# The h layer in row halves: x split in its natural layout, six half-height products, weights spread once

**Profiler page.** The page is one execution under the profiler, slowest core; times in us unless marked ns, Lnnn a source line. Parts: engine busy times, 40 slices in busy tenths (PEclk is TensorE's granted clock), DMA queues, the critical chain, the costliest instruction groups (busy, mean ns, idle before and its releaser), DMA issues.

```text
span 181.6 us, 3977 instructions
## 1 busy us (share of the span) xinstructions
PE 166.4 (92%) x1548; PEld 147.6 (81%) x1548; DVE 132.8 (73%) x330; ACT 81.5 (45%) x171; POOL 53.9 (30%) x51
## 2 busy tenths in 40 slices
PE   6799997899969567799999999999999999999993
PEld 6689785787957456587888989999999999999992
DVE  2688149979999999944868657787776777775563
ACT  3585199949899919271335222211223222121120
POOL 4315026020237765620244143122522211220000
PEclk9955599669999999999999999999999999999999
DMA  4699993228332111500000601144011111111104
GB/s 91 158 316 286 208 270 99 61 60 287 79 105 61 58 58 18 217 4 4 0 0 0 231 0 63 58 148 174 28 58 58 61 60 60 58 57 62 58 2 171
DMA packets 8097, 17.46 MB, mean 96 GB/s; under 512 B 1032, under 2 KB 1808, under 8 KB 7568
## 3 DMA queue, kind: packets, MB, share of 16 engines
q1 hardware_dynamic: 7488, 16.67, 29.7%
q10 hardware_dynamic: 592, 0.55, 1.3%
HBM read 13.02 MB, written 4.19 MB: 95 GB/s over the span
## 4 chain that ended last, share of the span: by engine, by line
PE 70%; DVE 21%; issue 3%; DMA 3%; ACT 1%; SPq 0%; DVEq 0%
PE bank L1000 31%; DVE xg L511 8%; PE bank L968 7%; PE bank L877 6%; PE bank L911 4%; PE bank L818 4%; DVE ysum L544 3%; PE bank L834 3%; DMA xn<-in_x 3%; PE bank L808 3%; DVE wg_up L520 2%; PE bank L795 2%; PE bank L810 2%; DVE wg_low L520 2%; PE bank L887 2%
## 5 line engine op out<-in xcount | busy, mean ns | idle before, releaser
L470 ACT ACTIVATE g<-top 128x1 f32<-128x1 f32 x16 | 4.7, 295 | 55.7 <-DVE top L717 55.7
L382 ACT ACTIVATE hact<-bank,h_bias 128x512 f32<-128x512 f32 x32 | 20.5, 682 | 8.3 <-PE bank L810 8.1
L511 DVE TENSOR_TENSOR xg<-xn,xg 64x1024 fp32r<-64x1024 f32 x16 | 21.5, 1343 | 2.0 <-ACT xg L335 1.5
L1000 PE MATMUL bank<-mxh,x1h 128*128 128x392 f32 (+1 forms) x64 | 20.6, 322 | 0.0
L834 PEld LDWEIGHTS bank<-small,hact 128*64 128x64 f32 x512 | 17.0, 143 | 4.4 <-issue 4.2
L1000 PE MATMUL bank<-mxh,wb_h 128*128 128x392 f32 (+1 forms) x64 | 20.5, 321 | 0.0
L808 PE MATMUL bank<-xg,wg_up 128*128 128x512 f32 x32 | 15.7, 491 | 4.9 <-DVE xg L511 2.8
L1000 PE MATMUL bank<-mxl,wb_h 128*128 128x392 f32 (+1 forms) x64 | 19.9, 311 | 0.0
L1000 PE MATMUL bank<-mxl,x1h 128*128 128x392 f32 (+1 forms) x64 | 19.9, 311 | 0.0
L1000 PE MATMUL bank<-mxh,wb_l 128*128 128x392 f32 (+1 forms) x64 | 19.9, 311 | 0.0
L1000 PE MATMUL bank<-mxh,x1l 128*128 128x392 f32 (+1 forms) x64 | 19.9, 310 | 0.0
(11 more groups left out here) (139 smaller groups left out, 387.7 us busy)
## 6 DMA issues: line engine op xcount, KB each, us to landing
xn<-in_x SPq DMA_DIRECT2D x16, 256.0 KB, 3.5
out<-wbase SPq DMA_DIRECT2D x15, 256.0 KB, 2.0
xt<-in_x_t SPq DMA_DIRECT2D x2, 1024.0 KB, 5.1
w_nat<-in_x_t SPq DMA_DIRECT2D x2, 1024.0 KB, 4.9
wbase<-in_W_base SPq DMA_DIRECT2D x4, 256.0 KB, 6.0
w_nat<-in_W SPq DMA_DIRECT2D x4, 256.0 KB, 9.8
xt<-in_dft SPq DMA_DIRECT2D x1, 512.0 KB, 4.3
b_t<-in_B SPq DMA_DIRECT2D x2, 256.0 KB, 7.6
```

Of the source, the lines that this page charges most:

```text
L382: a.activation(hact[:, t % 3, j, :], bank_a[j][:, :], ACT.Gelu, bias=h_bias[:, 2 * t + j:2 * t + j + 1]).then_inc(h_ready, 1)
L511: v.tensor_tensor(xg[t % 3][HP:P, :, :], xn[:, t % 3, :, :], xg[t % 3][0:HP, :, :].bitcast(fp32), ALU.subtract).then_inc(xl_ready, 1)
L1000: last = mm(slots[t % 3][h][:, 0:(NX0, NX1)[h]], lhs[grp % 2][:, k, n * P:(n + 1) * P], rhs[:, k, half_x[h]], start=(k == 0 and part == 0) ...
```

**Old kernel.**

| what | before |
| --- | --- |
| time, median of 3 runs | 182.89 us (182.51 to 184.79) |
| profiled execution | 183.68 us, span 181.6 us |
| PE (TensorE) busy | 166.4 us (92%) |
| DVE (VectorE) busy | 132.8 us (73%) |
| ACT (ScalarE) busy | 81.5 us (45%) |
| POOL (GpSimd) busy | 53.9 us (30%) |
| chain that ended last, shares of the span | L511 8%, L818 4% |
| DMA from 10 to 20 us | 281 GB/s |

**Reference program.**

```python
def _L0_cond_ref(x, session_ids, channel_counts, seq_lens, W_sess, b_sess, W2, b2):
    xm = x * cmask[:, :, None]
    W = W_sess[session_ids]
    b = b_sess[session_ids]
    h = jnp.einsum('bct,bch->bht', xm, W) + b[:, :, None]
    h = jax.nn.gelu(h, approximate=False)
    out = jnp.einsum('bht,hs->bst', h, W2) + b2[None, :, None]
    return out * tmask[:, None, :]

# _L0_ffn_ref: logits = flat @ Wr.T; top 2 of 4 experts, softmax gates;
# mid = einsum('tf,erf->ter', flat, A); delta = sum_e gates * (mid @ B^T) * SCALE
x = x + _L0_ffn_ref(_L0_cond_ref(...), L0_ffn_A, L0_ffn_B, L0_ffn_Wr)
x = x + _L1_ffn_ref(_L1_cond_ref(x, ...), ...)
```

**Change tried.** x is loaded as 128 rows x 512 and split in two tiles of the same shape, high and low, with four buffers. h is three products (high weights by high x, low weights by high x, high weights by low x) for the upper and the lower 64 rows of each tile, into two pairs of banks used in turn. The spread weights of all 16 tiles are kept, in five sets of 2, 2, 4, 4 and 4 tiles, written straight from the gathered bank by ScalarE (the lower half of the first set by VectorE). The kept rows are written to memory and read back with each row repeated 32 times; b2 is applied when mid is saved. The products g and wb come later, two banks serve y, there are more warm-up products at the start, and the last transpose of the second stage stands elsewhere.

```diff
     LANG_BIAS, SCALE0, SCALE1, NEG = 5.0, 4.0, 2.0, -3.0e38
-    WARM_UP, KEEP_UP = 9, 2
-    PER_BANK = 7
+    WARM_UP, KEEP_WARM = 16, 4
...
+    SETS = ((0, 2), (2, 4), (4, 8), (8, 12), (12, 16))
     FOLD = D // 2
     EARLY = 2 * GT
 
-    x_groups = x.rearrange("(g j b) c t -> (b c) g j t", j=2, b=QB // 2)
+    x_tiles = x.rearrange("(g b) c t -> (b c) g t", b=QB)
+    kept_rows = nc.dram_tensor("kept_rows", (QB, NT, NM), fp32, kind="Internal").ap()
...
-        w_dup = sb("w_dup", [P, 2, 2, GT, H])
-        zero_rows = w_dup[HP:P, 1, :, :, :].rearrange("p j n h -> p (j n h)")
-        wg_up = sb("wg_up", [P, 2, 2, GT, 2, H], f32r)
-        wg_low = sb("wg_low", [P, 2, 2, GT, 2, H], f32r)
+        wg = sb("wg", [P, NT, 2, 2, H], f32r)
...
+        xn = sb("xn", [P, 4, T])
+        xh = sb("xh", [P, 4, T], f32r)
+        xl = sb("xl", [P, 4, T], f32r)
         hact = sb("hact", [P, 3, 2, T])
-        spot = hact[:, 1:3, :, :].rearrange("p a j t -> p (a j t)")
         ysum = sb("ysum", [P, 3, NC, QB, C])
         mid = sb("mid", [P, NT, NM])
...
-        bank_m1 = (bank[6], bank[5])
+        bank_a, bank_y, bank_mid = (bank[0:2], bank[2:4]), bank[4:6], bank[6]
+        bank_gather, bank_wb, bank_g_t, bank_m2 = bank[7], bank[7], bank[7], bank[4]
+        bank_m1 = bank[2:4]
         slots = [(bank[0], bank[1]), (bank[2], bank[3]), (bank[4], bank[5])]
-        bank_gh, bank_x, bank_hbias = bank[6], bank[7], bank[5]
-
-        GATHER_AT = {1: 1, 4: 2, 7: 3}
-        DOUBLE_UP_AT = {2: 1, 5: 2, 8: 3}
-        SPREAD_LOW_AT = {2: 1, 5: 2, 8: 3}
-        SPREAD_UP_AT = {3: 1, 6: 2, 9: 3}
-        WB_AT = {5: 0, 6: 1, 7: 2, 8: 3}
-        rest_banks = [(bank[2 + n], range(n * PER_BANK, min(NT, (n + 1) * PER_BANK))) for n in range(3)]
+        bank_gh, bank_x, bank_hbias, bank_kept = bank[6], bank[7], bank[6], bank[6]
+
+        GATHER_AT = {0: 1, 2: 2, 6: 3, 8: 4}
+        G_AT = 4
+        WB_AT = {9: 0, 10: 1, 11: 2, 12: 3}
 
         block = ctx.enter_context(nc.Block())
 
...
             def load_x(t):
 
-                if t >= 3:
-                    sp.wait_ge(xl_ready, t - 2)
-                sp.dma_start(xn[:, t % 3, :, :], x_groups[:, t, :, :]).then_inc(x_in[t % 3], 16)
+                if t >= 4:
+                    sp.wait_ge(xl_ready, t - 3)
+                sp.dma_start(xn[:, t % 4, :], x_tiles[:, t, :]).then_inc(x_in[t % 4], 16)
 
...
             sp.dma_start(id_b[:, :], ids).then_inc(ids_in, 16)
-            load_x(0)
-            sp.wait_ge(x_in[0], 16)
             load_x(1)
+            load_x(2)
+            sp.wait_ge(x_in[1], 16)
+            sp.dma_start(enc[:, :], enc_in_).then_inc(enc_in, 16)
+            load_x(3)
+            load_x(4)
             sp.dma_start(dft_sb, dft).then_inc(dft_in, 16)
-            load_x(2)
-            sp.dma_start(enc[:, :], enc_in_).then_inc(enc_in, 16)
-            sp.dma_start(b1_t[:, :, :], b1_in_).then_inc(b1_in, 16)
+            sp.wait_ge(kept_saved, 1)
+            sp.dma_start(kept_rows.rearrange("b t n -> t b n"), kept[:, :]).then_inc(kept_out, 16)
+            load_x(5)
+            sp.wait_ge(kept_out, 16)
+            for b in range(QB):
+                sp.dma_start(mid[b * C:(b + 1) * C, :, :], kept_rows[b, :, :].partition_broadcast(C)).then_inc(kept_in, 16)
+            sp.dma_start(ax[:, :, :], ax_in_).then_inc(ax_in, 16)
+            load_x(6)
+            sp.dma_start(b0_t[:, :], b0_in_).then_inc(b0_in, 16)
             for k in range(NC):
                 load_rows(wbase, wbase_in_, k, wbase_in)
-            load_x(3)
-            sp.dma_start(ax[:, :, :], ax_in_).then_inc(ax_in, 16)
-            sp.dma_start(b0_t[:, :], b0_in_).then_inc(b0_in, 16)
-            load_x(4)
+            load_x(7)
+            sp.dma_start(b1_t[:, :, :], b1_in_).then_inc(b1_in, 16)
+            load_x(8)
             for k in range(NC):
                 load_rows(w_nat, w_in_, k, w_in)
-            load_x(5)
+            load_x(9)
             sp.dma_start(bias_b[:, :], b_base.partition_broadcast(P)).then_inc(bias_in, 16)
-            for t in range(6, NT):
+            for t in range(10, NT):
                 load_x(t)
-                if t == 9:
+                if t == 11:
                     load_group(0)
             for g in range(1, NG - 1):
...
+                low_part(w_l[:, k, :], w_nat[:, k, :], w_h[:, k, :], (wh_ready, k + 1), wl_ready)
+            for k in range(2):
+                low_part(w_l[:, k + 2, :], w_nat[:, k + 2, :], w_h[:, k + 2, :], (wh_ready, k + 3), wl_ready)
                 low_part(wb_l[:, k, :], wbase[:, k, :], wb_h[:, k, :], (wbh_ready, k + 1), wbl_ready)
-            for k in range(NC):
-                low_part(w_l[:, k, :], w_nat[:, k, :], w_h[:, k, :], (wh_ready, k + 1), wl_ready)
+            for k in range(2, NC):
+                low_part(wb_l[:, k, :], wbase[:, k, :], wb_h[:, k, :], (wbh_ready, k + 1), wbl_ready)
             gate_l0(0)
             low_part(mxl[:, :, 0:L1C], ax[:, :, :], mxh[:, :, 0:L1C], (axh_ready, 1), axl_ready)
             gate_l0(1)
...
         def _(act):
             a = nc.scalar
...
             def split_x(t):
 
-                act.wait_ge(x_in[t % 3], 16 * (t // 3 + 1))
-                a.activation(xg[t % 3][0:HP, :, :], xn[:, t % 3, :, :], ACT.Copy).then_inc(xh_ready, 1)
-
-            def double_low(k):
+                act.wait_ge(x_in[t % 4], 16 * (t // 4 + 1))
+                if t >= 4:
+                    act.wait_ge(a_done, 2 * (t - 3))
+                a.activation(xh[:, t % 4, :], xn[:, t % 4, :], ACT.Copy).then_inc(xh_ready, 1)
+
+            def spread_first():
+
+                act.wait_ge(gather_done, 1)
+                first, end = SETS[0]
+                for b in range(2):
+                    a.activation(wg[0:HP, first:end, :, b, :].rearrange("p n a h -> p (n a) h"),
+                                 bank_gather[0:HP, 0:(end - first) * 2 * H].rearrange("p (n h) -> p n h", h=H), ACT.Copy,
+                                 scale=pair[0:HP, b:b + 1]).then_inc(spread_top, 1)
+
+            def spread(k):
 
                 act.wait_ge(gather_done, k + 1)
-                if k >= 1:
-                    act.wait_ge(low_ready, 2 * k)
-                    act.wait_ge(up_ready, 2 * k)
-                else:
-                    act.wait_ge(zero_low, 1)
-                got = bank_gather[:, :].rearrange("p (n a h) -> p n a h", n=GT, a=2)
-                for j in range(2):
-                    a.activation(w_dup[0:HP, 1, j, :, :], got[j * HP:(j + 1) * HP, :, 1, :], ACT.Copy).then_inc(wdup_ready, 1)
-
-            def double_up(k, j):
-
-                got = bank_gather[:, :].rearrange("p (n a h) -> p n a h", n=GT, a=2)
-                for half in range(2):
-                    a.activation(w_dup[half * HP:(half + 1) * HP, 0, j, :, :], got[j * HP:(j + 1) * HP, :, 0, :],
-                                 ACT.Copy).then_inc(wdup_ready, 1)
+                first, end = SETS[k]
+                for b in range(2):
+                    a.activation(wg[:, first:end, :, b, :].rearrange("p n a h -> p (n a) h"),
+                                 bank_gather[:, 0:(end - first) * 2 * H].rearrange("p (n h) -> p n h", h=H), ACT.Copy,
+                                 scale=pair[:, b:b + 1]).then_inc(spread_ready, 1)
...
-            def save_rest(n):
-
-                act.wait_ge(rest_done, n + 1)
-                rest, tiles = rest_banks[n]
-                a.activation(mid[:, tiles.start:tiles.stop, :].rearrange("p n m -> p (n m)"), rest[:, 0:len(tiles) * NM], ACT.Copy,
-                             scale=b2_col).then_inc(rest_saved, 1)
 
...
-                    elif t == 1 and j == 0:
-                        act.wait_ge(rest_done, 3)
-                    a.activation(hact[:, t % 3, j, :], bank_a[j][:, :], ACT.Gelu,
+                    a.activation(hact[:, t % 3, j, :], bank_a[t % 2][j][:, :], ACT.Gelu,
...
 
             split_x(0)
-            double_low(0)
-            act.wait_ge(kept_done, 1)
-            a.activation(kept[:, :], bank[7][0:NB, 0:NM], ACT.Copy).then_inc(kept_saved, 1)
-            double_up(0, 0)
-            double_up(0, 1)
+            split_x(1)
+            spread_first()
             act.wait_ge(hbias_done, 1)
             for k in range(2):
                 a.activation(h_bias[k * H:(k + 1) * H, :], bank_hbias[k * H:(k + 1) * H, k:NB:2], ACT.Copy).then_inc(hbias_saved, 1)
-            split_x(1)
-            save_rest(0)
+            split_x(2)
             act.wait_ge(hbias_saved, 2)
             for t in range(NT):
                 gelu(t)
-                if t + 2 < NT:
-                    split_x(t + 2)
                 if t == 0:
-                    save_rest(1)
-                    save_rest(2)
+                    act.wait_ge(kept_done, 1)
+                    a.activation(kept[:, :], bank_kept[0:NB, NB:NB + NM], ACT.Copy).then_inc(kept_saved, 1)
+                if t + 3 < NT:
+                    split_x(t + 3)
+                if t == G_AT:
```

(233 more changed lines are left out.)

127 lines of the change are left out of this document (55 added, 72 removed).

**Effect.** Run time went down by 10.5%.

The changed kernel takes 162.69 us, the median of 10 runs (161.79 to 164.34), beside 183.16 us (180.45 to 184.96) for the kernel before on the same chip. The ratio is 0.895 with a 95% interval of 0.8905 to 0.9. The profiled execution took 164.41 us with a span of 162.1 us, 19.5 us less than the span before. The ratio leaves slow executions out, and both profiled ones are slow for their kernel (before 183.68 us at a mean granted clock of 0.944; after 164.41 us at 0.989, where nine of twelve executions had 0.997 or more), so the gain is taken by the ratio: near 19 us of 182.

A forecast was written before the change was run, and what follows sets the result against it. First-stage tiles at 3.0 us, with ScalarE to watch: 9.5 us start, 48 us tiles, 2 us tail, 5 us low clock end it near 64.5 us, 16.8 us sooner; plus a few tenths, less one for waits: 166.5 us, range 160 to 173.5.

The forecast's parts named there:

- VectorE sets the pace before: First stage of the kernel before: from about 25 us the chain of waits runs through VectorE, split of x 1.37 us a tile.
- saving of 11 us of split work: First stage, VectorE: split of x as 128 x 512 needs about 0.69 us, half of before; 11 us over 16 tiles.
- VectorE's 2.7 us a tile after the change: First stage: with the split halved and the spreads moved away, VectorE has near 2.7 us of work a tile.
- The small products for the kept part cost 7 us that the change removes: First stage, before 25 us: products putting the kept part on the rows, 4% of the span, about 7 us, go.
- ScalarE becomes the engine to watch: First stage after the change: GELUs and split 2.0 us a tile on ScalarE, with spreads and weight splits near 3.0 us.
- y at 0.93 us: First stage, TensorE at full clock: the products for y take 0.93 us a tile.
- 3.0 us a tile: First stage after the change: pace taken for the tiles, with ScalarE near 3.0 us and TensorE with gathers near 3.
- h costs three or six products of 0.23 us: First stage, TensorE: h takes three products of 0.23 us a tile if the row halves run together, six if not.
- Start 9.5 us, tiles 48 us, tail 2 us, 5 us for a low clock: 64.5 us: First stage summed: it ends near 64.5 us instead of 81.3 us, 16.8 us less; the low clock is early on.
- The second stage and the end: a few tenths: Behind the first stage: the work stays, and the shorter end adds a gain of a few tenths of a us.
- The 1 us set aside for new waits: Whole kernel: 1 us of the forecast gain given back for waits the change might add.
- The way to a slower kernel: First stage: halves not overlapping, half clock throughout, 5.6 us a tile, 203 us in all; slower by over 2% has 0.03.

**Why the prediction was right, and where its steps missed.**

The forecast was 166.5 us, the measured time 162.69 us, and the gain near 19 us of 182 by the ratio (0.895).

The main cause is that VectorE, which set the pace of the first stage's tiles, was relieved of about 1 us of work a tile. Two runs from opposite sides show it. The changed kernel with VectorE's split of x in two 64-row halves and the weight spreads back on VectorE took 174.29 us in place of 162.69 us, and its tiles went at 3.93 us again, like before (3.92 us; 3.25 us with the change). The kernel before with three other parts of the change (warm-up products, kept rows through memory, x loaded ahead of the weights) took 178.44 us, only 0.9% less than before (0.4 to 1.4%), at 3.97 us a tile with VectorE busy for 96%. So some 12 us of the gain hang on VectorE: 6.3 us on the split and 5.4 us on the spreads by the medians, 12.6 us in all by the ratios.

The rest shows as an earlier start. With VectorE's work given back, the changed kernel was still 3.6% faster than before (1.6 to 5.6%), about 6.5 us. Its trace has the GELU of tile 1 8.9 us earlier than before, and that of tile 15 by the same 8.9 us.

Step by step:

- **VectorE sets the pace before: right.** It was busy for 91% of the stretch from the GELU of tile 1 to that of tile 15. The forecast saving of 11 us of split work was near: 1372 ns became 773 ns, 0.60 us a tile and not 0.68 us. VectorE's 2.7 us a tile after the change came out as 2.46 us. The chain before ran through VectorE from 25 us on as said, but for 32.7 to 41.6 us, where it ran through TensorE.
- **The small products for the kept part cost 7 us that the change removes: right as a length, wrong as a gain.** That length was taken at half clock. The granted clock fell to 0.59 and then 0.50 behind a microsecond in which TensorE was busy for only 0.14 us, and stayed there till 22 us. With that gap filled by five idle products and nothing else, tile 1 came 5.9 us earlier in the trace and tile 15 4.0 us, as x came late behind it, and the kernel gained 2.4 us by the ratio. With the small products taken out besides and x loaded earlier, the time was the same (178.44 us beside 178.60 us): at full clock their removal shows no gain of its own there. With the kept rows through memory and the loads in their old order, the kernel before was 1.8% slower.
- **ScalarE becomes the engine to watch: wrong.** It is busy for 34.4 of 45.5 us (76%) between the two GELUs, TensorE for 42.2 us (93%). From 34 us to the end of the stage TensorE is busy for 96% and VectorE still for 94%. The chain after runs through TensorE, tile by tile: 0.90 us for h, 1.08 us for y, 0.48 us for mid, and 0.42 us for wb where it stands, 2.46 to 2.88 us. The forecast had y at 0.93 us. Its 3.0 us a tile came near all the same, since it had TensorE near 3 us too.
- **h costs three or six products of 0.23 us: between the two.** Six products of 64 rows take 0.90 us, as much as the four of 128 rows before (4 x 0.23 us). They overlap in pairs, also with the three of one half written first (161.64 us, no difference). The new form of h gives TensorE nothing; it is what lets x be split in 128 rows.
- **Start 9.5 us, tiles 48 us, tail 2 us, 5 us for a low clock: 64.5 us, measured 62.55 us.** The first h product comes at 9.71 us. From there to the last GELU it is 49.0 us and not 53 us. The low clock of the start is gone: in the profiled execution it is at its full level till 30.7 us and at half only to about 34.1 us, which costs some 1.7 us and not 5 us, and at a mean granted clock of 0.997 or more next to nothing. The pace was 3.25 us and not 3.0 us, with one new wait in it, of which more below; behind that wait, from tile 5 to tile 15, it is 3.03 us. The tail is 3.9 us from the last GELU on and not 2 us, as long as it was before (3.8 us). TensorE is busy for 3.76 us of it, with two products y, two mid and the transposes of the gates' product. The misses partly cancel, and that is luck.
- **The second stage and the end: a few tenths.** It gave 0.8 us. The 1 us set aside for new waits was not needed besides, as the new wait is in the pace already. With these and the 2 us above, the time came 3.8 us below the forecast of 166.5 us, inside the range of 160 to 173.5 us.
- **The way to a slower kernel, row halves one after the other at half clock throughout (203 us), did not come up**: the row halves overlap, and the clock was at half for only 3.4 us of the tiles.

The new wait: between the GELUs of tiles 4 and 5 ScalarE waited 4.33 us for x, and that for tile 7, whose split stands ahead of the GELU of tile 5 in its program. The DMA engines were full (load share 1.05), and W_base's 1 MB was issued just ahead of that tile. The timeline of ScalarE after:

```profile
22.01 1.25 ACT L373 ACTIVATE hact<-bank,h_bias 128x512 f32<-128x512 f32 x2
27.59 0.63 ACT L336 ACTIVATE xh<-xn 128x512 fp32r<-128x512 f32 x1 [4.33 <-DMA xn<-in_x]
28.12 0.36 ACT L419 ACTIVATE even<-bank 128x256 f32<-128x256 f32 x1
28.39 1.26 ACT L373 ACTIVATE hact<-bank,h_bias 128x512 f32<-128x512 f32 x2
```

The two GELUs stand 6.38 us apart, where the pace is 3.25 us. TensorE was busy for 0.29 us of the stretch from 28 to 30 us, and the clock went to half just behind it. With the products of one row half ahead of the other's, ScalarE waited 3.59 us at the same place, TensorE was busy for 0.92 us of the stretch from 28 to 29 us, the clock stayed full, and the pace was 3.07 us. No run took this wait away, so its price is not measured.

What stays open: 4.2 us by the medians, 4.9 us by the ratios, lie between the kernel before with the early part changed (178.44 us) and the changed kernel with VectorE's work given back (174.29 us). In the traces 2.7 us are there at tile 1 already, where the kernel before still has the product g (3.27 us on TensorE), which the change puts off. ScalarE's shorter splits and copies and the double banks for h may be in the rest, and no run parts them. Nor does any run show why the three early parts together give 6.0 us of the span between two traces and 1.6 us by the ratio of many executions.

**What to carry to other kernels.**

Where one engine is busy for over 90% of a stage, price each change by what it takes from that engine in that stage; work taken off another engine leaves the pace where it was (3.97 us a tile without the small products). An earlier start moves the whole stage only if the loads keep up: with x late, 5.9 us at tile 1 became 4.0 us at tile 15, with x in time 6.3 us became 5.6 us. Once that engine is relieved, another is close behind: here TensorE at 96% beside VectorE at 94%. On VectorE an instruction over 64 partitions took as long as one over 128 with the same columns (0.79 and 0.85 us beside 0.77 us), and ScalarE's split fell from 1.05 us for 64x1024 to 0.63 us for 128x512, so a layout that fills the partitions is worth more products on TensorE, where halves overlap. When a transfer is put into a shared queue, look at what stands behind it: here it was x, and the kernel became 1.8% slower in place of 0.9% faster.

**What the runs showed of the hardware that was not expected.**

- **Row halves overlapped in both orders in which they were written.** With three products of the upper half written ahead of three of the lower, all four xh products still ran before both xl products, and six took 0.90 us. The Trainium skill ("TensorEngine Tiling (Array Packing)", Key Properties) says that different tiles can load weights and multiply in parallel, and the trace agrees: four loads of 0.18 us ended within 0.30 us. The Trainium skill ("TensorE: Matmul & The Clock Gate", The mechanism) also says that matmuls start and end strictly in program order; here the starts in the trace differ, and the measurement decides.
- **VectorE and GpSimd hold each other up.** In the changed kernel the split of x took 0.68 us at 22.12 us and 1.13 us at 52.59 us, and a product of 128x32 elements 1.21 us at 50.56 us, where another small one took 0.19 us. The other way about, the same GpSimd instruction took 1.30 us at 22.41 us, while the split of x ran that had started at 22.12 us, and 1.05 us at 26.95 us with VectorE idle. The timelines of VectorE and of GpSimd after:

```profile
50.56 1.21 DVE L546 TENSOR_TENSOR r<-r,id_b 128x32 f32<-128x32 f32 x1
...
52.59 1.13 DVE L499 TENSOR_TENSOR xl<-xn,xh 128x512 fp32r<-128x512 f32 x1
...
57.47 0.19 DVE L582 TENSOR_TENSOR r<-r,s 128x32 f32<-128x32 f32 x1
```

```profile
50.43 1.28 POOL L274 TENSOR_TENSOR wb_l<-wbase,wb_h 128x512 fp32r<-128x512 f32 x1
51.89 1.28 POOL L274 TENSOR_TENSOR select<-w_nat,select 128x512 fp32r<-128x512 f32 x1 [0.18 <-ACT select L360]
```

  Both long ones end 0.06 and 0.55 us behind the GpSimd instruction that had started before them (51.71 and 53.17 us), the second after its own 0.6 us of work. The Trainium skill ("SBUF — State Buffer", Who interferes with whom) says that a VectorE instruction with two inputs in SBUF contends with a GpSimd instruction that reads SBUF. These rows agree; no run here changed it by itself.
